# A two-layer graph network on one core: set-up and node counting in one stage, Pool's gathers of layer 0 written out, and the last stage's constant added by DVE

## The chip, the core and the metric

The kernel runs on one core of a Trainium2 chip. TensorE (PE) multiplies matrices into PSUM, VectorE (DVE) and ScalarE (ACT) work on rows of 128 partitions, GpSimd (Pool) issues the indirect DMAs, and SyncE (SP) issues most of the plain ones; ACT has a DMA queue of its own. The metric is the device time of one execution in microseconds (us). Lower is better.

## The reference

Node features x are 50000 x 256, and there are 12500 edges (src, dst, type), sorted by dst. All is f32.

```python
h = relu(layernorm(x))
for l in range(3):                                   # first sub-network
    e = relu((h[dst] - h[src]) @ thetas[l].T + h[src] @ phis[l].T)
    agg = segment_max(e, src, 50000); agg = where(agg < -1e30, 0, agg)
    h = relu((agg - mean(agg, 0)) * rsqrt(var(agg, 0) + 1e-5) * gammas[l] + betas[l])
x = x + h
h = relu(layernorm(x))                               # second sub-network
m = clifford(h[src] * rel[type], msg_w, msg_b) * sigmoid(rel[type] @ gate_w.T + gate_b)
m = m * max(deg_src[src] * deg_dst[dst], 1) ** -0.5
x = x + clifford(h + segment_sum(m, dst, 50000), upd_w, upd_b)
```

`clifford` is a 256 x 256 linear layer whose matrix is put together from four 64 x 64 blades with signs, and a bias. A node that is no edge's src has the same row c = relu(const) in every layer, so that x + c is all that the first sub-network gives it.

## The kernel before

Edges are padded to 100 tiles of 128; a chunk is two tiles (50 chunks). The program is a row of stages (`run(...)`), and between two stages all engines meet at a barrier. Inside a stage each engine has its own list of instructions, in program order, and engines wait for one another on semaphores. `staged` writes a software pipeline with a hardware loop over rounds of slots; `steps` writes the same pipeline out in full, one instruction after the other.

**Set-up** (`setup`, lines 224 to 410). SP loads the three edge lists (six DMAs, L275, L276), then six weight matrices (L284), 32 blades (L288), the relation table (L290) and 17 small rows and columns (L291 to L298). DVE makes the ids into floats (L312), PE turns them, DVE splits them into high and low part (`m.hl`, L326), subtracts the weights (L341) when `w_in` has come, negates blades (L346) when `c_in` has come, copies turned weights out of PSUM (L351), takes the biases (L357, after `b_in`) and the four gate products (L365).

**Counting** (`count_nodes`). For each of 100 tiles DVE writes four one-hot matrices (L436, L440) by comparing an iota with `m.hl`, and PE adds their products up (L480, L482). Then DVE makes prefix sums and a node table (L446 to L467), and SP stores it (L503). ACT, which has nothing else to do here, issues 24 DMAs of 1000 rows each that copy the first 24000 rows of x to out (L497); the other 26000 rows follow in layer 0, one DMA for each chunk (L705).

**Layer 0** (`rank_and_layer0`). For each chunk Pool copies four index columns into small tiles `gi` (L573), waits for its own copies, issues four gathers of x rows (L579), and, five chunks behind, two scatters of finished rows into `m.sorted` (L586). This is a hardware loop with six slots. DVE takes the statistics of gathered rows (L606, L607), computes ranks and places; ACT normalises; PE turns and multiplies (L743, L752).

**First maxima, layers 1 and 2, last rows** follow; in these Pool's indirect DMAs are written out (L936, L1014).

**Last stage** (`nodes_and_messages`). 98 turns of 512 rows each. SP loads x + c rows or finished rows (`xs`, six buffers), four turns ahead. DVE adds the constant row `m.cb` (L1558), takes statistics (L1562, L1567) and scales (L1574, L1575), three turns ahead; ACT takes the root and normalises; PE turns h (L1484) and multiplies with the update matrix (L1494), after a bf16 product (L1491) that writes the constant and the bias, split in three parts, into the bank first; DVE adds bank and `xs` (L1580, `results`), and SP stores. The messages are woven into turns 3 to 87: DVE multiplies by relations (L1588) in turns 0 to 48, PE multiplies (L1513) and sums equal targets (L1526). Pool gathers for the messages and at the end adds their sums to out. The order within a turn is the list at lines 1531 to 1547 (PE) and 1607 to 1631 (DVE).

Of the kernel before, what the change touches and what calls it, by code (L numbers as in the profile page):

```python
# [4 lines left out]
F32 = mybir.dt.float32  # L5
# [10 lines left out]
L = 3  # L16
# [112 lines left out]
def program(nc, x, src, dst, typ, thetas, phis, gammas, betas, rel, msg_w, msg_b, upd_w, upd_b, gate_w, gate_b, out):  # L129
    ctx = ExitStack()  # L130
    with ctx:
# [76 lines left out]
        run(setup)  # L208
        run(count_nodes)
# [14 lines left out]
def setup(nc, m):  # L224

    sb, sem, ps = m.sb, m.sem, m.psum
    ids = sb("ids", [TILES, 3, P], I32)
    idf = sb("idf", [TILES, 3, P], F32)
    raw = m.big[:, 0:2 * 2 * L * D].rearrange("p (w l h k) -> p w l h k", w=2, l=L, h=2)
    cliff = m.big[:, 3072:3072 + 2 * 2 * D].rearrange("p (w h k) -> p w h k", w=2, h=2)  # L230
    relr = m.big[:, 4096:4096 + 4 * (D + 1)].rearrange("p (t k) -> p t k", t=4)
    rowb = m.big[:, 5200:5200 + 4 * D].rearrange("p (w k) -> p w k", w=4)
    bcol = m.big[:, 6300:6302]
    bcols = m.big[:, 6400:6400 + 2 * P].rearrange("p (h k) -> p h k", h=2)
    gz = m.big[:, 6700:6708]
    iotai = m.big[:, 7000:7000 + LO].bitcast(I32)
    idi = m.big[:, 8000:8000 + 6 * TILES].bitcast(I32).rearrange("p (w t) -> p w t", w=6)
    idc = m.big[:, 9000:9000 + 4 * TILES].rearrange("p (w t) -> p w t", w=4)
# [3 lines left out]
    kup_ready, msg_ps, gate_z, gate_s, rel_out, bc_ready = (sem(n) for n in ("kup_ready", "msg_ps", "gate_z", "gate_s", "rel_out", "bc_ready"))  # L242
    dve_own, pool_own = sem("dve_own0"), sem("pool_own0")
    top_ready, top_ps, dst_out = sem("top_ready"), sem("top_ps"), sem("dst_out")
    top = m.big[0:TILES, 9500:9501]
    tops = m.big[0:1, 9600:9600 + 4 * TILES].rearrange("p (w t) -> p w t", w=4)
    topi = m.big[0:1, 10100:10100 + TILES].bitcast(I32)
    NEG = {(0, 3), (1, 2), (2, 3)}
    BLOCK = [[0, 1, 2, 3], [1, 0, 3, 2], [2, 3, 0, 1], [3, 2, 1, 0]]

    with nc.Block() as block:
        @block.gpsimd
        def _(g):
# [15 lines left out]
            g.iota(iotai, pattern=[[1, LO]], base=0, channel_multiplier=0).then_inc(consts, 1)  # L269

        @block.sync
        def _(sp):
            sp.wait_ge(init, 1)
            for w, v in enumerate((m.src, m.dst, m.typ)):
                sp.dma_start(ids[0:LAST, w, :], v[0:LAST * P].rearrange("(t p) -> t p", p=P)).then_inc(ids_in, 16)  # L275
                sp.dma_start(ids[LAST:LAST + 1, w, 0:LASTN],  # L276
                             v[LAST * P:E].rearrange("(a p) -> a p", a=1)).then_inc(ids_in, 16)
# [25 lines left out]
            sp.wait_ge(dst_out, 16)  # L303

        @block.vector
        def _(v):
            chain = Chain(v, dve_own)
            v.wait_ge(consts, 1)
            v.tensor_copy(m.identb[:, :], m.ident[:, :])
            v.tensor_copy(m.iota[:, :], iotai)  # L310
            v.wait_ge(ids_in, 6 * 16)
            v.tensor_copy(idf[:, :, :], ids[:, :, :]).then_inc(idf_ready, 1)  # L312
            v.wait_ge(idf_ready, 1)
            v.tensor_reduce(top, idf[:, 1, :], mybir.AxisListType.X, ALU.max).then_inc(top_ready, 1)
# [15 lines left out]
            v.wait_ge(top_ps, 1)  # L330
            chain(v.tensor_copy(tops[:, 0, :], ps[0:1, 7, 0:TILES]))
            chain(v.tensor_copy(topi, tops[:, 0, :]))
            chain(v.tensor_scalar(topi, topi, 9, None, ALU.arith_shift_right))
            chain(v.tensor_copy(tops[:, 1, :], topi))
            chain(v.tensor_scalar(tops[:, 2, :], tops[:, 0, :], float(N - ROWS), float(TURNS - 1), ALU.is_ge, ALU.mult))
            chain(v.tensor_tensor(tops[:, 3, :], tops[:, 1, :], tops[:, 2, :], ALU.max))
            v.tensor_scalar(m.need[:, :], tops[:, 3, :], 1.0, None, ALU.add)

            v.wait_ge(w_in, 6 * 16)
            for l in range(L):  # L340
                v.tensor_sub(raw[:, 1, l, :, :], raw[:, 1, l, :, :], raw[:, 0, l, :, :]).then_inc(wd_ready, 1)  # L341
            v.wait_ge(c_in, 32 * 16)
            for a, b in sorted(NEG):
                s = 64 * (a % 2)
                blk = cliff[s:s + 64, :, a // 2, 64 * b:64 * b + 64]
                last = v.tensor_scalar(blk, blk, -1.0, None, ALU.mult)  # L346
            last.then_inc(cl_ready, 1)
            for n in range(2 * L):
                v.wait_ge(w_ps, n + 1)
                l, w = n // 2, n % 2  # L350
                v.tensor_copy(m.wt[:, l, w, :, :], ps[:, 2 + n % 2, :].rearrange("p (h k) -> p h k", h=2)).then_inc(w_used, 1)  # L351

            v.wait_ge(cl_ps, 1)
            v.tensor_copy(m.upd[:, :, :].rearrange("p h (c b) -> p h b c", b=4),
                          ps[:, 4, :].rearrange("p (h b c) -> p h b c", h=2, b=4)).then_inc(kup_ready, 1)
            v.wait_ge(b_in, 17 * 16)
            v.tensor_copy(m.updb[:, :].rearrange("p (c b) -> p b c", b=4), rowb[:, 2, :].rearrange("p (b c) -> p b c", b=4))  # L357
            v.tensor_copy(rowb[:, 1, :].rearrange("p (b c) -> p b c", b=4), rowb[:, 0, :].rearrange("p (c b) -> p b c", b=4))
            for h in range(2):
                last = v.tensor_scalar(bcols[:, h, :], m.ones[:, :], bcol[:, h:h + 1], None, ALU.mult)  # L360
            last.then_inc(bc_ready, 1)
            v.wait_ge(bc_ready, 1)
            v.wait_ge(r_in, 16)
            for t in range(4):
                chain(v.scalar_tensor_tensor(rowb[0:RT, 3, :], relr[0:RT, t, 0:D], 1.0, rowb[0:RT, 1, :], ALU.mult, ALU.mult,  # L365
                                             accum_out=gz[0:RT, 1 + t:2 + t]))
            v.engine_nop().then_inc(gate_z, 1)
            v.wait_ge(msg_ps, 1)
            v.tensor_copy(m.msg[:, :, :], ps[:, 5, :].rearrange("p (h k) -> p h k", h=2))
            chain(v.tensor_copy(m.msgb[:, :], ps[:, 6, 0:D]))  # L370

        @block.scalar
        def _(a):
            a.wait_ge(gate_z, 1)
            a.activation(relr[0:RT, :, D], gz[0:RT, 1:5], ACT.Sigmoid, bias=gz[0:RT, 0:1]).then_inc(gate_s, 1)

        @block.tensor
        def _(pe):
            pe.wait_ge(idf_ready, 1)
            for w in range(3):  # L380
                last = pe.transpose(ps[:, 0, w * P:w * P + TILES], idf[:, w, :], m.ident[0:TILES, 0:TILES])
            last.then_inc(id_ps, 1)
            pe.wait_ge(top_ready, 1)
            pe.transpose(ps[0:1, 7, 0:TILES], top, m.ident[0:TILES, 0:TILES]).then_inc(top_ps, 1)
            pe.wait_ge(wd_ready, L)
            for n in range(2 * L):
                l, w = n // 2, n % 2
                if n >= 2:
                    pe.wait_ge(w_used, n - 1)
                for kh in range(2):  # L390
                    for oh in range(2):
                        last = pe.transpose(ps[:, 2 + n % 2, kh * D + oh * P:kh * D + oh * P + P],
                                            raw[:, w, l, oh, kh * P:kh * P + P], m.ident[:, :])
# [1260 lines left out]
```

## Time and profile before

| | us |
|---|---|
| median of 3 runs | 2181.25 (2175.96 to 2181.59) |
| the profiled execution | 2187.35 |
| its span | 2185.6 |
| PE busy | 1713.6 (78%) |
| DVE busy | 1529.4 (70%) |
| Pool busy | 1254.4 (57%) |
| ACT busy | 1038.7 (48%) |

An engine's busy time is an average over stages that have different limits, so the stages have to be read one by one. Set-up runs from 0 to 56 us, counting to 151.8 us (its first one-hot starts at 56.36 us), layer 0 to about 606 us, and the last stage from 1446 us on. The turns of the last stage are cut at DVE's addition of the constant: turn 0's window starts at 1458.3 us, turn 20's at 1612.3, turn 50's at 1835.0 and turn 86's at 2102.4.

### The profile page before, as it was taken

The page shows a single profiled execution, that of the slowest core. Times are in us where ns is not written, and L with a number is a line of the kernel's source. Part 1 is how long each engine was busy: PE and PEld are TensorE (multiplying, and loading weights), DVE is VectorE, ACT ScalarE, POOL GpSimd, SP SyncE. Part 2 cuts the span into 40 slices and gives each one's busy share as a digit, 9 for nine tenths or more (in the row PEclk, how much of TensorE's full clock was granted, in tenths as well). Part 3 has the DMA queues.
Part 4 walks back from the last instruction along what each step waited for, and adds up shares of the span by engine and source line. Part 5 has one row for each costly group of instructions (what it writes and reads, how often), then busy time and mean ns, then how long its engine had stood idle before and what let it go on. Part 6 is the DMA issues. An engine that isn't in the chain of part 4 may idle for free. (4 is left out here: it accounts for less than half of the span.)

```text
span 2185.6 us, 36770 instructions
## 1 busy us (share of the span) xinstructions
PE 1713.6 (78%) x9170; PEld 1421.0 (65%) x9170; DVE 1529.4 (70%) x4923; ACT 1038.7 (48%) x2746; POOL 1254.4 (57%) x1337
## 2 busy tenths in 40 slices
PE   2748777877645497988979755548999999999995
PEld 1427666666523386777867554437888888888884
DVE  3978878877758633774457677767888887777773
ACT  0005444444336661668246556644455555555553
POOL 0017777777657677667766455657775555545412
PEclk9979999899855598999999989979999999999998
DMA  2956766666654255884589657746676766777753
GB/s 67 319 175 198 218 210 207 214 208 212 199 106 103 66 152 110 97 94 94 155 98 95 91 168 225 231 165 213 211 245 227 232 211 178 190 188 187 191 176 111
DMA packets 200270, 373.64 MB, mean 171 GB/s; under 512 B 54492, under 2 KB 138510, under 8 KB 198970
## 3 DMA queue, kind: packets, MB, share of 16 engines
q0 software_dynamic: 65600, 127.71, 29.1%
q1 hardware_dynamic: 132186, 193.36, 28.3%
q10 hardware_dynamic: 2368, 51.20, 7.2%
q8 instruction: 51, 0.84, 0.2%
q14 instruction: 65, 0.53, 0.1%
HBM read 231.20 MB, written 196.67 MB: 196 GB/s over the span
## 5 line engine op out<-in xcount | busy, mean ns | idle before, releaser
L1494 PE MATMUL banks<-upd,wt 128*128 128x256 f32 x1568 | 373.1, 381 | 0.0
L1494 PEld LDWEIGHTS banks<-upd,wt 128*128 128x128 f32 x1568 | 300.0, 191 | 44.0 <-issue 0.3
L1421 POOL DMA_INDIRECT out<-big,first_dst x100 | 160.2, 1602 | 220.5 <-issue 122.0
L1014 POOL DMA_INDIRECT own_rows<-projected,pidx x200 | 189.0, 945 | 92.5 <-PE banks L1088 41.5
L936 POOL DMA_INDIRECT meta<-node_table,gidx x200 | 192.7, 963 | 70.3 <-issue 60.6
L1580 DVE TENSOR_TENSOR xs<-banks,xs 128x512 f32<-128x512 f32 x196 | 134.7, 687 | 98.5 <-PE banks L1494 98.2
L1433 ACT ACTIVATE h_m<-h_m,nmr_m,rstd_m 128x256 f32<-128x256 f32 x392 | 202.4, 593 | 0.4 <-DVE nmr_m L1575 0.4
L1079 PE MATMUL banks<-big,wt 128*128 (+1 forms) x800 | 192.5, 383 | 0.0
L1036 ACT ACTIVATE big<-summed_l 128x256 f32 (+1 forms) x200 | 81.5, 409 | 222.6 <-DVE summed_l L1128 222.6
L752 PE MATMUL banks<-wt,hT 128*128 128x256 f32 x800 | 186.8, 387 | 0.0
L1120 DVE TENSOR_TENSOR_SCAN maxima_l<-reset,maxima_l,banks 128x256 f32<-128x256 f32 (+1 forms) x200 | 138.5, 734 | 58.0 <-PE banks L1088 56.6
L1067 PE MATMUL banks<-wt,big 128*128 128x256 f32 x800 | 175.7, 383 | 0.0
L1442 ACT ACTIVATE wt<-banks 128x512 f32<-128x512 f32 x196 | 114.1, 592 | 116.6 <-PE banks L1484 116.5
L1067 PEld LDWEIGHTS banks<-wt,big 128*128 128x128 f32 x800 | 154.2, 193 | 21.7
L1079 PEld LDWEIGHTS banks<-big,wt 128*128 128x128 f32 x800 | 153.5, 192 | 21.3
L752 PEld LDWEIGHTS banks<-wt,hT 128*128 128x128 f32 x800 | 150.9, 194 | 19.0
L1197 POOL DMA_INDIRECT out<-base_x,last_src x100 | 98.4, 984 | 97.4 <-DVE base_x L1290 68.8
L743 PE MATMUL banks<-ident,h 128*128 128x128 f32 x400 | 67.7, 324 | 105.1 <-ACT h L688 105.1
L1484 PE MATMUL banks<-ident,h_m 128*128 128x128 f32 x784 | 120.5, 277 | 31.0 <-ACT h_m L1433 31.0
L1114 DVE COPY own_rows<-banks 128x512 f32<-128x512 f32 x100 | 69.2, 692 | 106.6 <-PE banks L1067 106.6
L1409 POOL DMA_INDIRECT rel_m<-rel_table,gidx x100 | 97.4, 974 | 72.3 <-DVE big L1588 49.1
L1562 DVE BATCH_NORM_STATS2 stats_m<-h_m 128x6 f32<-128x256 f32 x392 | 136.8, 411 | 0.1
(269 smaller groups left out, 4027.6 us busy)
## 6 DMA issues: line engine op xcount, KB each, us to landing
xs<-out SPq DMA_DIRECT2D x98, 512.0 KB, 5.2
out<-xs SPq DMA_DIRECT2D x98, 512.0 KB, 3.3
out<-in_x ACTq DMA_DIRECT2D x50, 520.0 KB
projected<-own_rows SPq DMA_DIRECT2D x100, 256.0 KB, 2.2
out<-in_x ACTq DMA_DIRECT2D x24, 1000.0 KB
rows_f<-sorted_edges SPq DMA_DIRECT2D x50, 256.0 KB
same<-sorted_edges SPq DMA_DIRECT2D x50, 256.0 KB, 3.5
projected<-hrow SPq DMA_DIRECT2D x50, 256.0 KB, 2.2
```

The costliest lines, as they stand in the source:

```text
L752: last = pe.matmul(ps[:, 2, u * D:u * D + D], hT[:, n, u * P:u * P + P], m.wt[:, 0, n // 2, n % 2, :], start=(n == 0), stop=(n == 3))
L936: g.indirect_dma_start(out=to[:, t, :], out_offset=None, in_=m.node_table, in_offset=bass.IndirectOffsetOnAxis(ap=m.gidx[:, end, t:t + 1], ...
L1014: g.indirect_dma_start(out=rows[:, 2 * q + u, :], out_offset=None, in_=m.projected, in_offset=bass.IndirectOffsetOnAxis(ap=m.pidx[:, 2 * c ...
L1067: last = pe.matmul(ps[:, q, u * D:u * D + D], m.feat[:, kh, at_u:at_u + P], m.wt[:, l, 0, kh, :], start=(kh == 0), stop=(kh == 1))
L1079: last = pe.matmul(ps[:, SLOTS + q, h * CW:h * CW + CW], m.wt[:, l, 1, kh, h * P:h * P + P], m.feat[:, kh, at(c)], start=False, stop=True, ...
L1120: last = v.tensor_tensor_scan(maxima[:, q % 2, h, :], m.reset[:, bass.ds(c * CW, CW)], ps[:, q, h * CW:h * CW + CW], maxima[:, 1 - q % 2, ...
L1421: g.indirect_dma_start(out=m.out, out_offset=bass.IndirectOffsetOnAxis(ap=m.first_dst[:, t:t + 1], axis=0), in_=rows[:, t, :], in_offset=N ...
L1433: last = a.activation(row, row, ACT.Relu, bias=nmr[:, c % 2, n:n + 1], scale=rstd[:, c % 2, n:n + 1])
L1484: last = pe.transpose(ps[:, b, n * D + kh * P:n * D + kh * P + P], h[:, c % 3, 2 * b + n, kh * P:kh * P + P], m.ident[:, :])
L1494: last = pe.matmul(ps[:, 2 + b, n * D:n * D + D], hT[:, c % 2, 2 * b + n, kh * P:kh * P + P], m.upd[:, kh, :], start=False, stop=True, ski ...
L1562: last = v.bn_stats(stats[:, n, :], h[:, c % 3, n, :])
L1580: v.tensor_tensor(half, ps[:, 2 + b, :].rearrange("p (g k) -> p g k", g=2), half, ALU.add).then_inc(res_ready, 1)
```

## The change

Four things are changed.

1. `setup` and `count_nodes` become one stage, `ids_weights_and_counts`. One-hots of 40 tiles are made right after the ids; then come DVE's part in the weights, blades and gate products; then the other 60 tiles. PE turns the weights after its 48th tile. ACT takes over copies out of PSUM and the biases, loads one of the three edge lists, and issues the 24 copies of x as soon as the edge lists have come. SP's list of weight loads keeps its order. The weights have buffers of their own, so that the one-hots in `m.big` don't overwrite them. The bf16 copies of the prefix sums are made after the table.
2. In layer 0 Pool's loop is written out with `steps`; the gathers take their indices from `m.gidx` itself, so that the `gi` copies and the wait for them are gone. The 12 small memsets go from Pool to DVE.
3. In the last stage PE's product L1491 is gone. DVE adds `m.cbb`, the constant plus the bias, to `xs` in place (`add_bias`, 128 x 1024 f32) at the end of each turn, three turns ahead, and `results` waits for it.
4. `m.cb` is one row instead of two, read twice through an access pattern with a step of zero (`repeated`).

```diff
-        run(setup)
-        run(count_nodes)
+        run(ids_weights_and_counts)
...
-        m.cb = sb("cb", [P, 2, D], F32)
+        m.cb = sb("cb", [P, D], F32)
+        m.cbb = sb("cbb", [P, D], F32)
...
-def setup(nc, m):
+def ids_weights_and_counts(nc, m):
...
+    raw = sb("raw", [P, 2, L, 2, D], F32)
+    cliff = sb("cliff", [P, 2, 2, D], F32)
...
+    DVE_SPLIT, PE_SPLIT = 40, 48
...
+    def load_ids(eng, w, v):
+        eng.wait_ge(init, 1)
+        eng.dma_start(ids[0:LAST, w, :], v[0:LAST * P].rearrange("(t p) -> t p", p=P)).then_inc(ids_in, 16)
+        eng.dma_start(ids[LAST:LAST + 1, w, 0:LASTN], v[LAST * P:E].rearrange("(a p) -> a p", a=1)).then_inc(ids_in, 16)
...
         @block.sync
         def _(sp):
+            load_ids(sp, 0, m.src)
+            load_ids(sp, 2, m.typ)
             sp.wait_ge(ids_in, 6 * 16)
...
             sp.dma_start(m.rel_table.rearrange("(t p) k -> p t k", p=RT), relr[0:RT, :, :]).then_inc(rel_out, 16)
+            sp.wait_ge(table_ready, 1)
+            for h in range(2):
+                sp.dma_start(m.node_table.rearrange("(h p k) w -> h p (k w)", h=2, p=P)[h],
+                             table[:, h, :, :].rearrange("p k w -> p (k w)")).then_inc(table_out, 16)
...
         @block.vector
...
+            def hots(t, q, turn):
...
+            staged(v, DVE_SPLIT, DS, (0, hots))
+
+            v.tensor_copy(m.srcf[:, :], pid[:, 0, :])
+            v.tensor_copy(m.numbers[:, :, :].rearrange("p t w -> p w t"), pid)
+            chain(v.tensor_copy(idc[:, 0:3, :], pid))
...
             v.wait_ge(w_in, 6 * 16)
             for l in range(L):
                 v.tensor_sub(raw[:, 1, l, :, :], raw[:, 1, l, :, :], raw[:, 0, l, :, :]).then_inc(wd_ready, 1)
             v.wait_ge(c_in, 32 * 16)
...
             last.then_inc(cl_ready, 1)
-            for n in range(2 * L):
-                v.wait_ge(w_ps, n + 1)
...
+            v.wait_ge(gate_row, 1)
             v.wait_ge(r_in, 16)
             for t in range(4):
...
+            staged(v, TILES - DVE_SPLIT, DS, (0, lambda t, q, turn: hots(t + DVE_SPLIT, q, turn)))
...
+        @block.scalar
+        def _(a):
+            load_ids(a, 1, m.dst)
+            a.wait_ge(ids_in, 6 * 16)
+            for k in range(EARLY):
+                part = slice(k * COPY_EARLY, (k + 1) * COPY_EARLY)
+                a.dma_start(m.out[part, :], m.x[part, :]).then_inc(m.copied, 16)
+            a.wait_ge(b_in, 17 * 16)
+            a.activation(m.updb[:, :].rearrange("p (c b) -> p b c", b=4), rowb[:, 2, :].rearrange("p (b c) -> p b c", b=4), ACT.Copy)
+            a.activation(rowb[:, 1, :].rearrange("p (b c) -> p b c", b=4), rowb[:, 0, :].rearrange("p (c b) -> p b c", b=4),
+                         ACT.Copy).then_inc(gate_row, 1)
...
+            for n in range(2 * L):
+                a.wait_ge(w_ps, n + 1)
...
         @block.tensor
...
+            staged(pe, PE_SPLIT, DS, (0, count))
+            pe.wait_ge(wd_ready, L)
+            for n in range(2 * L):
...
+            staged(pe, TILES - PE_SPLIT, DS, (0, lambda t, q, turn: count(t + PE_SPLIT, q, turn)))
...
 def rank_and_layer0(nc, m):
...
-            for j in range(TS):
-                g.memset(row[j][:, C_META:SW], 0.0)
-
-            def gather(c, q, turn):
-                g.wait_ge(scattered[q], turn * 32)
-                for u in range(2):
-                    last = g.tensor_copy(gi[2 * q + u][:, :], m.gidx[:, 0:2, bass.ds(c * 2 + u, 1)].rearrange("p w a -> p (w a)"))
-                last.then_inc(idx_ready, 1)
-                g.wait_ge(idx_ready, c + 1)
-                settle(g, m)
...
+            def gather(c):
+
+                q = c % SLOTS
+                if c >= SLOTS:
+                    g.wait_ge(scattered[q], c // SLOTS * 32)
+                for u in range(2):
+                    t, j = 2 * c + u, 2 * q + u
                     for w, to in enumerate((row[j][:, C_X:C_X + D], xd[j][:, :])):
                         g.indirect_dma_start(out=to, out_offset=None, in_=m.x,
+                                             in_offset=bass.IndirectOffsetOnAxis(ap=m.gidx[:, w, t:t + 1], axis=0)).then_inc(gathered[q], 16)
...
-            staged(g, CHUNKS, SLOTS, (0, scatter), (5, gather))
+            steps(CHUNKS, (0, scatter), (5, gather))
...
+def repeated(t, times):
+
+    row = t[:, :]
+    return bass.AP(tensor=row.tensor, offset=row.offset, ap=[row.ap[0], [0, times], row.ap[1]])
...
+            v.tensor_copy(m.cb[:, :], ps[:, 6, 0:D])
+            v.tensor_tensor(m.cbb[:, :], ps[:, 6, 0:D], m.updb[:, :], ALU.add)
...
-                pe.matmul(ps[:, 2 + b, :].rearrange("p (g k) -> p g k", g=2), m.pick[:, :], twice, start=True, stop=True)
                 for n in range(2):
                     for kh in range(2):
                         last = pe.matmul(ps[:, 2 + b, n * D:n * D + D], hT[:, c % 2, 2 * b + n, kh * P:kh * P + P], m.upd[:, kh, :],
-                                         start=False, stop=True, skip_group_check=True)
+                                         start=(kh == 0), stop=(kh == 1))
...
+            def add_bias(c):
+
+                v.wait_ge(row_ready, c + 1)
+                v.tensor_tensor(xs[:, c % XS, :, :], xs[:, c % XS, :, :], repeated(m.cbb, 4), ALU.add).then_inc(bias_ready, 1)
...
             def results(c, b):
                 v.wait_ge(out_ps, 2 * c + b + 1)
+                v.wait_ge(bias_ready, c + 1)
...
                     v.wait_ge(stats_ready, s + 4)
                     aggregate(s + 3)
+                    add_bias(s + 3)
```

## Rows read from the trace of the kernel before

**Rows 1.** Stretches: busy time of each engine (instructions), TensorE clock, DMA share.

```profile
0.00:56.30 56.30, 12.37 (x44) 9.48 (x44) 16.84 (x53) 1.58 (x2) 3.12 (x15) 0.93 0.26 65
56.30:135.90 79.60, 64.37 (x406) 32.68 (x406) 78.55 (x401) 0.00 (x0) 0.00 (x0) 0.97 0.95 309
151.80:606.00 454.20, 340.17 (x2004) 285.85 (x2004) 347.27 (x1555) 198.10 (x401) 318.06 (x412) 0.89 0.66 204
1458.30:1612.30 154.00, 144.69 (x751) 123.59 (x750) 122.67 (x383) 75.32 (x162) 117.74 (x119) 0.98 0.66 210
1612.30:1835.00 222.70, 220.66 (x1168) 191.30 (x1167) 185.91 (x585) 118.24 (x246) 132.35 (x125) 1.00 0.70 222
1835.00:2102.40 267.40, 265.98 (x1408) 230.76 (x1407) 190.18 (x592) 143.11 (x295) 120.60 (x76) 1.00 0.73 185
2102.40:2150.00 47.60, 47.60 (x260) 41.62 (x259) 40.06 (x128) 31.40 (x67) 6.77 (x4) 1.00 0.65 208
```

**Rows 2.** Timeline of the set-up: start, length, engine, line, operation, [idle before].

```profile
5.19 2.12 SPq L276 DMA_DIRECT2D ids<-in_edge_type  x1
10.65 0.36 DVE L312 CAST idf<-ids 100x384 f32<-100x384 int32 x1 [6.22 <-DMA ids<-in_edge_type]
...
14.61 0.21 DVE L326 CAST hl<-big 128x100 f32<-128x100 int32 x1
...
36.38 0.69 DVE L346 TENSOR_SCALAR big<-big 64x128 f32<-64x128 f32 x3 [15.39 <-DMA big<-in_L_gnn_upd_w]
...
45.50 0.40 DVE L357 COPY updb<-big 128x256 f32<-128x256 f32 x1 [2.30 <-DMA bet<-in_L_gnn_betas]
...
56.36 0.29 DVE L436 TENSOR_SCALAR big<-iota,hl 128x256 bf16<-128x256 bf16 x1 [3.41 <-PEq L205]
```

**Rows 3.** DMA queues from 57 to 129 us: packets, MB, share of 16 engines.

```profile
q10 hardware_dynamic: 720, 23.55, 100.1%
```

**Rows 4.** DMA packets from 180.6 to 181.5 us, in layer 0 beside a copy.

```profile
DMA packets 0, 0.00 MB, mean 0 GB/s; under 512 B 0, under 2 KB 0, under 8 KB 0
```

**Rows 5.** Last stage: a gather's issue; queues, 1708.15 to 1709.35, 1709.40 to 1710.30.

```profile
1706.93 0.94 POOL L1409 DMA_INDIRECT rel_m<-rel_table,gidx  x1 [0.30 <-issue]
...
q1 hardware_dynamic: 101, 0.41, 102.9%
...
q0 software_dynamic: 15, 0.06, 50.6%
```

**Rows 6.** Timeline of Pool in layer 0, one chunk of two tiles.

```profile
360.99 0.31 POOL L573 COPY gi<-gidx 128x2 int32 x2
362.16 1.00 POOL L579 DMA_INDIRECT row<-in_x,gi  x1 [0.86 <-POOL gi L573]
...
367.23 1.00 POOL L586 DMA_INDIRECT sorted_edges<-row,place  x1 [0.30 <-issue]
...
369.52 0.31 POOL L573 COPY gi<-gidx 128x2 int32 x2
```

**Rows 7.** Groups by line, layer 0, DVE: busy us, mean ns; idle before.

```profile
L606 DVE BATCH_NORM_STATS2 stats<-xd 128x6 f32<-128x256 f32 x68 | 28.4, 418 | 52.0 <-DMA xd<-in_x,gi 52.0
L606 DVE BATCH_NORM_STATS2 stats<-same 128x6 f32<-128x256 f32 x32 | 13.4, 418 | 15.9 <-DMA same<-in_x,gi 15.9
L617 DVE RECIPROCAL rstd<-std 128x4 f32<-128x4 f32 x50 | 8.9, 178 | 18.8 <-ACT std L701 18.8
```

**Rows 8.** Costliest groups of the page: Pool's indirect DMAs that are written out.

```profile
L1014 POOL DMA_INDIRECT own_rows<-projected,pidx x200 | 189.0, 945 | 92.5 <-PE banks L1088 41.5
```

**Rows 9.** Timeline of the last stage, one half turn: TensorE and two DVE additions.

```profile
1702.58 0.38 PE L1491 MATMUL banks<-terms,pick 128*128 128x512 bf16 x1
1702.79 1.89 PE L1494 MATMUL banks<-upd,wt 128*128 128x256 f32 x8
...
1708.06 1.29 DVE L1558 TENSOR_TENSOR h_m<-xs,cb 128x512 f32<-128x512 f32 x2
```

**Rows 10.** Groups by line of DVE in the last stage, from 1500 us on.

```profile
L1574 DVE RECIPROCAL rstd_m<-std_m 128x4 f32<-128x4 f32 x90 | 16.0, 178 | 32.8 <-ACT std_m L1446 32.4 <-issue 0.4
```

More of the change, by code:

```diff
@@ L228, in setup @@
     idf = sb("idf", [TILES, 3, P], F32)
[L229 to L235, printed above, removed]
@@ L303, in _ @@
             sp.wait_ge(dst_out, 16)
+            sp.wait_ge(table_out, 32)
         @block.vector
@@ L356, in _ @@
[L356 to L362, printed above, removed]
+            v.wait_ge(gate_row, 1)
@@ L471, in _ @@
             pe.sem_inc(hots_used.sem, hots_used.ahead)
+            pe.wait_ge(consts, 1)
             for n in range(4):
                 pe.matmul(ps[:, n, 0:LO], m.zerob[:, 0:P], m.zerob[:, :], start=True, stop=True)
+            pe.wait_ge(idf_ready, 1)
+            for w in range(3):
+                last = pe.transpose(ps[:, 7, w * P:w * P + TILES], idf[:, w, :], m.ident[0:TILES, 0:TILES])
+            last.then_inc(id_ps, 1)
             def count(t, q, turn):
@@ L484, in count @@
                 last.then_inc(hots_used.sem, 1)
-            staged(pe, TILES, DS, (0, count))
-            pe.matmul(ps[:, 5, 0:1], m.ones[:, :], m.ones[:, 0:1], start=True, stop=True).then_inc(cnt_ps, 1)
-            pe.wait_ge(tot_ready, 1)
-            pe.matmul(ps[:, 4, 0:2], m.before[:, :], incl[:, :, LO - 1], start=True, stop=False)
-            pe.matmul(ps[:, 4, 1:2], m.ones[:, :], incl[:, 0, LO - 1:LO], start=False, stop=True).then_inc(off_ps, 1)
-        @block.scalar
-        def _(a):
-            for k in range(EARLY):
-                part = slice(k * COPY_EARLY, (k + 1) * COPY_EARLY)
-                a.dma_start(m.out[part, :], m.x[part, :]).then_inc(m.copied, 16)
@@ new lines, in _ @@
+            pe.wait_ge(cl_ready, 1)
+            pe.wait_ge(w_used, 2 * L)
+            for kh in range(2):
+                for oh in range(2):
+                    last = pe.transpose(ps[:, 4, kh * D + oh * P:kh * D + oh * P + P],
+                                        cliff[:, 1, oh, kh * P:kh * P + P], m.ident[:, :])
+            last.then_inc(cl_ps, 1)
+            pe.wait_ge(top_ready, 1)
+            pe.transpose(ps[0:1, 7, 400:400 + TILES], top[:, :], m.ident[0:TILES, 0:TILES]).then_inc(top_ps, 1)
@@ L508, in rank_and_layer0 @@
+            pe.wait_ge(bc_ready, 1)
+            for kh in range(2):
+                for mh in range(2):
+                    pe.matmul(ps[:, 5, kh * D:kh * D + D], cliff[:, 0, mh, kh * P:kh * P + P], m.upd[:, mh, :],
+                              start=(mh == 0), stop=(mh == 1))
+            for mh in range(2):
+                last = pe.matmul(ps[:, 4, 0:D], bcols[:, mh, :], m.upd[:, mh, :], start=(mh == 0), stop=(mh == 1))
+            last.then_inc(msg_ps, 1)
 def rank_and_layer0(nc, m):
@@ L597, in _ @@
             v.sem_inc(compared.sem, compared.ahead)
+            for j in range(TS):
+                v.memset(row[j][:, C_META:SW], 0.0)
             v.memset(first_to[:, 0:GW - P], 1.0)
@@ L1474, in _ @@
         def _(pe):
-            row = m.terms[:, 1, :]
-            twice = bass.AP(tensor=row.tensor, offset=row.offset, ap=[row.ap[0], [0, 2], row.ap[1]])
             def turn_h(c, b):
```

233 lines of the change are left out of this document (98 added, 135 removed).

## The prediction, made before the changed kernel ran

> **What bounds the kernel now.** I read the stretches first, stage by stage, then the timelines of the stages that the change touches, then the DMA view, since the change moves 24 MB of copies. The stretches [rows 1] show four regimes. Up to 56.3 us no engine works even a third of the time: the set-up waits for loads. In the counting stage DVE is busy in 78.6 of 79.6 us and the DMA engines in 0.95 of the time, with copies that nobody waits for. In layer 0 DVE is busy in 76% and PE in 75%, and neither is the bound: Pool issues indirect DMAs without a pause [rows 6], and DVE waits for their landing, 52.0 + 15.9 us over the stage [rows 7]. In the last stage PE is the bound: busy in 220.7 of 222.7 us in turns 20 to 50 and in 266.0 of 267.4 us in turns 50 to 86, where DVE works 185.9 and 190.2 us.
>
> **Part 1, set-up and counting in one stage.** What goes: the edge lists come earlier, since ACT issues one of three; SP's last list ended at 7.31 us and the floats followed at 10.65 [rows 2]. Two of six issues less put that at about 8.2 us, a gain of 2.4. The one-hots then start about 3 us later, at 11.2 (from 10.65 to the last piece of `m.hl` at 14.8 it is 4.2 now, with four operations more), instead of 56.36. One tile costs 79.6 us / 100 = 0.79 us of DVE [rows 1]; 40 tiles end at 42.8. The other copies, the maximum and the three subtractions are some 4 us of DVE: 46.8.
>
> Now DVE waits for `c_in`, and ACT, for DVE's sake, for `b_in`. Behind these waits stand 60 tiles on DVE, PE's counts, the table, SP's store of it and the barrier: all of this is on the path. Before, these loads came at 36.3 and 45.5 us, with the DMA engines otherwise idle [rows 2]. After, the 24 copies stand in ACT's queue from about 9 us on. In the counting stage 720 packets took all 16 engines for 72 us; half of them are the 4-byte ends, so that it is 360 of 64 KB, one per copy and engine, 3.2 us each and 77 us for 24 [rows 3]. The loads' end has two bounds. If the copies do not hold them up, they end about 43 us (45.5 less 2.4), and DVE does not wait. If they do, they end at the latest when all is done: 9.5 + 77 + the set-up's own 0.26 x 56.3 = 14.6 us of DMA work [rows 1], 101 us.
>
> Which end is nearer is read from two places. Where copies of layer 0 hold the engines, no packet of any queue starts for 0.9 us, though two gathers have been issued [rows 4]: a long packet is not interrupted. And in the last stage a gather issued at 1706.93 gets nothing between 1708.15 and 1709.35, while 101 packets of SP's queue start; right behind them both queues start packets [rows 5]. I read this as turns: an engine serves one DMA's share from one queue, then one from the other. SP has 58 DMAs before `b_in` is full (2 stores, 6 matrices, 32 blades, 1 table, 17 small), and for each share served a copy of 3.2 us goes first, until the 24 copies are used up. The 6 matrices are through after 8 turns (9.5 + 8 x 3.2 + some 4 of their own = 39 us, in time for DVE), but only 16 blades by the end of the copies. So I take the late end: `c_in` about 93, `b_in` 99, ACT's two copies 1 us, DVE's four products 2 us: 102. Then 60 x 0.79 = 47.4 to 149.5, and the tail from the end of counting to the next stage as now (151.8 - 135.9 = 15.9, less 1 for the bf16 copies made later): 164.4. That is 13 us later than 151.8 [rows 1]; with a little for PE's turning of weights between tiles 48 and 49 (at most 2, since eight slots are ahead) I take **+14**. The other end: DVE goes on at 49.5, counts to 97 and the stage ends at 112 to 113, **-39**.
>
> The Trainium skill, page "DMA: Bandwidth & Descriptors", section "Queues, rings and completion order", says that each DMA engine goes round the queues that have work and drains one whole packet from one before it switches. By that rule the sum would be the +14 above; a rule of equal bytes would give nearly the -39, and no row here shows a long queue of copies beside SP's loads.
>
> **Part 2, Pool in layer 0.** A chunk takes Pool 369.52 - 360.99 = 8.53 us [rows 6]: two index copies 0.31, their wait 0.86, and six indirect DMAs. Without copies and wait the first gather follows the last scatter by the 0.30 us that stands before every other DMA: 8.53 - 0.31 - 0.86 + 0.30 = 7.66. Indirect DMAs that are written out, with indices from a wide tile, take 945 ns in the layers, no more than the loop's 0.95 to 1.00 [rows 8]. Next in line is DVE: 347.3 us busy [rows 1] and 18.8 of waiting for the root [rows 7] are 366 / 50 = 7.3 us a chunk, 7.5 with its short gaps. It stays just under 7.66, so Pool remains the bound; the 12 memsets it takes over cost it under 1 us before any gather has landed. 50 x 0.87 = 43.5, and I take **-43**. Bounds: -48 (Pool's memsets gone and everything hidden) and 0, if a written-out DMA should need the time saved.
>
> **Part 3, the last stage.** PE loses L1491. Its record is 0.38 us, but the next product starts 0.21 us after it [rows 9], so a turn loses 2 x 0.21 = 0.42 us of PE. DVE gains one addition of 1024 columns a turn. Not in the trace; two of 512 take 1.29 us together [rows 9], and less one small operation's 0.18 [rows 10] it is 1.1. I take 1.2. The addition stands between the last aggregate and the next reciprocal, where DVE now idles 32.8 us / 90 = 0.36 us a turn for ACT's root [rows 10]. This wait is filled, and the net price is 0.84 us. The new wait in `results` is for an addition made three turns earlier on the same engine; nothing queues behind it. The constant read with a step of zero has the same number of elements, and I cost it at nothing.
>
> By stretches [rows 1]: turns 20 to 50: DVE 185.9 + 30 x 1.2 = 222, with small gaps 225; PE 222.7 - 12.6 = 210. DVE becomes the bound: +2, and as two nearly full engines meet, +5. Turns 50 to 86: PE 267.4 - 15.1 = 252, DVE 190.2 + 43.2 = 233: PE stays the bound, -15, I take -13. Turns 0 to 20: DVE 122.7 + 24 = 147, PE 145.6 + its waits: -2. The three turns ahead of turn 0 are DVE's: +2.5. From turn 86 on ten turns take 47.6 us, 4.76 each with PE busy throughout, and DVE grows from 40.1 to 52 less what it hides: +4. Sum **-4**. Bounds: -12 (all of it overlaps) and +17 (1.28 each, the root's wait not filled).
>
> **Sum.** 2187.35 + 14 - 43 - 4 = 2154.4 us for the profiled execution. This one lies 6.1 us above the median 2181.25, so I predict 2148 us.
>
> **The rivals.**
>
> *The loads are not held up.* Then part 1 is -39: 2148 - 53 = 2095. For it: SP's loads are small (0.26 of the DMA time in 56 us), and if an engine empties all that stands in SP's ring in its turn, they are through by 45 to 50. Against it: the pattern of rows 5. In between, if several shares go in one turn: loads at 60 to 85 us, 2105 to 2138.
>
> *Pool's time is not in the copies.* If a written-out indirect DMA with its wait takes 1.42 us instead of 1.26, or DVE needs 8.5 us once nothing else holds it, part 2 is worth nothing: 2191. Against it: rows 8, and the 68 us that DVE waits for gathers.
>
> *Slower: the addition costs DVE much more than its elements say.* All stretches from turn 0 on are 691.7 us with DVE busy in 538.9, about 549 with gaps. With 95 additions of x us DVE needs 549 + 95 x; it cancels the gain of 33 us and more from x = 1.9. At twice the row's time, 2.58 us (the step of zero, or both operands and the result in one memory, read at half rate), the last stage is 794, the whole 2250. Against it: L1558 adds from the same memory at the plain rate.
>
> **How the numbers follow.** Forecast 0.52 (2136 to 2162 by its own bounds), in between 0.15, not held up 0.20, Pool no faster 0.06, the dear addition 0.04, others 0.03. The range 2092 to 2166 takes in the first three. From no change I can tell 0.3%, 6.5 us: faster 0.87, same 0.04, slower 0.09.
>
> **What would show it.** Layer 0 starts at about 166 us, with DVE idle for some 45 us before the blades' negation, and the copies' DMA share at 1.0 from 9 to 95 us; a start at 113 makes part 1 wrong. Pool's scatter-to-scatter period is 7.66 us and DVE's wait for gathers falls to a few us; a period over 8 makes part 2 wrong. The addition's mean is about 1.2 us, the idle time before the reciprocal is gone, PE has pauses in turns 20 to 50 and none in 50 to 86. A slower last stage by over 15 us makes part 3 wrong.

## The result, and the profile after

The changed kernel takes 2166.7 us (median of 16 runs, 2155.2 to 2177.9). The kernel before took 2179.3 us beside it (16 runs, 2176.0 to 2186.1). The ratio is 0.9941, with a 95% interval of 0.9926 to 0.9956: faster by 12.6 us, 0.6%, where I had forecast 33 us less (2148) and a range up to 2166. The profiled execution took 2166.23 us.

Stage by stage, in the two profiled executions: layer 0 starts 31.4 us later (183.22 against 151.79, forecast +14), lasts 48.0 us less (409.0 against 457.0, forecast -43), and the last stage lasts 0.5 us less (742.5 against 743.0, forecast -4). The stages between, whose code is untouched or nearly so, are together 4.1 us shorter; the profiled execution before lies 8.1 us above its own median, which fits this.

The stretches after, with the columns of [rows 1]. The first three are the merged stage, the fourth layer 0, the last four turns 0 to 20, 20 to 50, 50 to 86 and on to 96.

```profile
13.75:45.50 31.75, 25.41 (x158) 13.33 (x159) 31.75 (x162) 1.28 (x1) 0.00 (x0) 1.00 0.98 333
45.50:120.40 74.90, 0.48 (x4) 0.19 (x3) 5.71 (x21) 1.65 (x4) 0.00 (x0) 0.53 0.66 212
120.40:170.00 49.60, 39.35 (x271) 23.83 (x271) 48.60 (x242) 5.97 (x9) 0.00 (x0) 0.96 0.04 11
183.20:589.00 405.80, 322.37 (x2004) 273.43 (x2004) 344.43 (x1567) 198.05 (x401) 302.51 (x300) 0.94 0.77 229
1439.90:1603.30 163.40, 140.45 (x708) 119.43 (x708) 142.89 (x404) 76.74 (x162) 127.26 (x119) 0.95 0.62 200
1603.30:1825.20 221.90, 210.78 (x1110) 183.54 (x1109) 215.21 (x616) 116.81 (x246) 141.34 (x122) 0.99 0.70 222
1825.20:2081.20 256.00, 250.86 (x1334) 219.47 (x1333) 226.13 (x627) 142.79 (x296) 130.13 (x77) 1.00 0.75 192
2081.20:2128.00 46.80, 44.25 (x228) 36.31 (x227) 46.37 (x129) 30.13 (x63) 8.73 (x6) 1.00 0.65 201
```

The second line is the loss: 74.9 us in which DVE works 5.7 and PE 0.5. The first and third are the one-hots of 40 and 60 tiles, at the rate of before. The timeline shows what the hole waits for; the lines of SP, DVE and ACT stand in order of time, and answer to those of [rows 2].

```profile
14.26 1.80 SPq L301 DMA_DIRECT2D raw<-in_L_gnn_thetas  x1
16.11 25.28 SPq L301 DMA_DIRECT2D raw<-in_L_gnn_phis  x1
41.42 54.80 SPq L305 DMA_DIRECT2D cliff<-in_L_gnn_msg_w  x16
91.92 1.89 DVE L370 TENSOR_TENSOR raw<-raw 128x512 f32<-128x512 f32 x3 [44.98 <-DMA raw<-in_L_gnn_phis]
...
96.27 10.19 SPq L305 DMA_DIRECT2D cliff<-in_L_gnn_upd_w  x16
106.50 0.49 SPq L307 DMA_DIRECT2D relr<-in_L_gnn_relation_emb  x1
...
107.96 0.69 DVE L375 TENSOR_SCALAR cliff<-cliff 64x128 f32<-64x128 f32 x3 [14.14 <-DMA cliff<-in_L_gnn_upd_w]
...
114.94 0.43 SPq L315 DMA_DIRECT2D bet<-in_L_gnn_betas  x1
117.41 0.65 ACT L427 ACTIVATE updb<-rowb 128x256 f32<-128x256 f32 x1 [89.83 <-DMA bet<-in_L_gnn_betas]
...
118.51 0.43 DVE L380 SCALAR_TENSOR_TENSOR rowb<-relr,rowb 125x256 f32<-125x256 f32 x1 [9.85 <-ACT rowb L428]
```

The six matrices came at 91.9 us; by the end of the copies I had counted on these and 16 blades. And SP was not ahead with its list: issuing its sixth matrix took it 25.28 us instead of 0.5, and the first 16 blades 54.80 instead of 10.19. When the last packets of the copies ran, from 86 to 89 us, SP was at its fifth blade of 32. The 46 issues that were left, about 0.6 us each with the gap behind it, set the rest, and the last load came at 117.4, not at 99.

SP's list of issues already set the loads' end before, with no copy beside it. From 10.64 to 43.72 us SP issued one load after the other without a pause, and the last load came at 45.5 [rows 2]. Two lines of SP in the kernel before, 16 blades and the last row:

```profile
14.40 10.15 SPq L288 DMA_DIRECT2D big<-in_L_gnn_msg_w  x16
...
43.29 0.43 SPq L298 DMA_DIRECT2D bet<-in_L_gnn_betas  x1
```

The DMA queues from 24 to 64 us (columns as in [rows 3]; q10 holds ACT's copies, q1 SP's loads):

```profile
q10 hardware_dynamic: 416, 13.31, 96.8%
q1 hardware_dynamic: 415, 0.41, 4.5%
```

The two queues got through the same number of packets, 416 and 415. One of SP's is a row of 1 KB, or the 4-byte end of a load; one of the copies' is 64 KB, or its end of 4 bytes. Equal counts alone would also come of long turns of equal length, say 16 packets of one queue and then 16 of the other. The single records rule this out. Where no other engine's packets fall between, they alternate: a row starts at 25.560 us, the end of a copy at 25.602, a row at 25.608, the next 64 KB at 25.650. So a turn is one packet, one descriptor of the DMA, and the long one takes some 3 us.

Pool in layer 0, one chunk, from its first scatter to the next chunk's, answers to [rows 6]:

```profile
360.12 1.00 POOL L579 DMA_INDIRECT sorted_edges<-row,place  x1 [0.30 <-issue]
361.43 0.99 POOL L579 DMA_INDIRECT sorted_edges<-row,place  x1 [0.31 <-issue]
362.72 1.00 POOL L572 DMA_INDIRECT row<-in_x,gidx  x1 [0.30 <-issue]
...
367.82 1.00 POOL L579 DMA_INDIRECT sorted_edges<-row,place  x1 [0.30 <-issue]
```

Copies and wait are gone: 367.82 - 360.12 = 7.70 us, where it was 8.53. DVE's wait for the gathers is down to 24 us, where I had expected a few us (columns as in [rows 7]):

```profile
L601 DVE BATCH_NORM_STATS2 stats<-xd 128x6 f32<-128x256 f32 x68 | 28.3, 416 | 20.1 <-DMA xd<-in_x,gidx 20.1
...
L601 DVE BATCH_NORM_STATS2 stats<-same 128x6 f32<-128x256 f32 x32 | 13.3, 415 | 4.0 <-DMA same<-in_x,gidx 4.0
```

DVE in the last stage from 1500 us on, answering to [rows 10]: the addition and the reciprocal behind it.

```profile
L1560 DVE TENSOR_TENSOR xs<-xs,cbb 128x1024 f32<-128x1024 f32 x88 | 105.0, 1193 | 0.0
...
L1576 DVE RECIPROCAL rstd_m<-std_m 128x4 f32<-128x4 f32 x88 | 14.9, 170 | 0.0
```

### The profile page after: what moved, and what is told of

It is laid out like the page before. It is cut to its first block and busy times, and to the rows that moved or that the text cites. A ratio compares the mean times of both kernels' runs of the same rounds, so it can differ in the third digit from the quotient of the medians.

```text
span 2164.5 us, 36221 instructions
## 1 busy us (share of the span) xinstructions
PE 1659.1 (77%) x8974; PEld 1384.4 (64%) x8974; DVE 1615.1 (75%) x5020; ACT 1046.5 (48%) x2760; POOL 1276.3 (59%) x1225
## 5 line engine op out<-in xcount | busy, mean ns | idle before, releaser
L1491 PE MATMUL banks<-upd,wt 128*128 128x256 f32 x1568 | 374.7, 382 | 2.3 <-DVE xs L1583 1.6
L1491 PEld LDWEIGHTS banks<-upd,wt 128*128 128x128 f32 x1568 | 289.6, 192 | 39.3 <-issue 4.8
L1422 POOL DMA_INDIRECT out<-big,first_dst x100 | 168.8, 1688 | 198.8 <-issue 118.3
L931 POOL DMA_INDIRECT meta<-node_table,gidx x200 | 197.8, 989 | 70.3 <-issue 60.6
L572 POOL DMA_INDIRECT row<-in_x,gidx x68 | 69.1, 1016 | 200.5 <-issue 200.5
L1583 DVE TENSOR_TENSOR xs<-banks,xs 128x512 f32<-128x512 f32 x196 | 134.1, 684 | 42.3 <-PE banks L1491 42.0
L1447 ACT ACTIVATE std_m<-mv_m,eps 128x4 f32<-128x4 f32 x98 | 29.1, 297 | 250.6 <-DVE mv_m L1569 250.6
L1410 POOL DMA_INDIRECT rel_m<-rel_table,gidx x100 | 110.2, 1102 | 61.6 <-DVE big L1591 38.7
## 6 DMA issues: line engine op xcount, KB each, us to landing
projected<-own_rows SPq DMA_DIRECT2D x100, 256.0 KB, 2.2
rows_f<-sorted_edges SPq DMA_DIRECT2D x50, 256.0 KB
same<-sorted_edges SPq DMA_DIRECT2D x50, 256.0 KB, 3.5
projected<-hrow SPq DMA_DIRECT2D x50, 256.0 KB, 2.5
```

What stands on the lines that cost most here:

```text
L931: g.indirect_dma_start(out=to[:, t, :], out_offset=None, in_=m.node_table, in_offset=bass.IndirectOffsetOnAxis(ap=m.gidx[:, end, t:t + 1], ...
L1410: g.indirect_dma_start(out=rel[:, j % LD, u, :], out_offset=None, in_=m.rel_table, in_offset=bass.IndirectOffsetOnAxis(ap=m.gidx[:, 2, t:t ...
L1422: g.indirect_dma_start(out=m.out, out_offset=bass.IndirectOffsetOnAxis(ap=m.first_dst[:, t:t + 1], axis=0), in_=rows[:, t, :], in_offset=N ...
L1491: last = pe.matmul(ps[:, 2 + b, n * D:n * D + D], hT[:, c % 2, 2 * b + n, kh * P:kh * P + P], m.upd[:, kh, :], start=(kh == 0), stop=(kh = ...
L1583: v.tensor_tensor(half, ps[:, 2 + b, :].rearrange("p (g k) -> p g k", g=2), half, ALU.add).then_inc(res_ready, 1)
```

## The experiments

My theories after the result. For part 1: an engine serves the two queues by turns of one descriptor, so that a descriptor of 64 KB goes in front of every second row of SP's. For part 3: turns 0 to 20 gave away what turns 50 to 86 won (163.4 against 154.0 us, and 256.0 against 267.4 [rows 1]). The rivals stand in the expectations. Every run had the kernel before timed beside it (2176.6 to 2180.1 us).

**The three parts, one at a time.** First, set-up and counting as before, in the changed kernel (the diffs show the lines that matter):

```diff
-        run(ids_weights_and_counts)
+        run(setup)
+        run(count_nodes)
...
```

> The changed kernel with set-up and counting as two stages again, as before (parts 2 and 3 of the change stay). Theory 1 (the merged stage loses about 31 us, as the profiled execution says): layer 0 starts at about 152 us instead of 183, and the median falls from 2167 to about 2135. Rival (the stage really costs the +14 that I forecast, and the rest of what is missing was lost in parts 2 and 3): 2150 to 2153.

Measured 2126.6 us, ratio 0.9760 (0.9729 to 0.9791), 8 us below what theory 1 expected. Layer 0 starts at 152.2. Against the changed kernel that makes part 1 dearer still, 40 us, of which the stage shows 31. Most of the rest stands in `last_rows`, which no part of this edit touches. First the changed kernel's stretch, then this run's:

```profile
1228.60:1422.00 193.40, 98.71 (x652) 87.01 (x652) 132.68 (x430) 113.83 (x253) 98.57 (x100) 0.89 0.63 195
```

```profile
1196.30:1383.00 186.70, 92.02 (x652) 80.00 (x652) 132.67 (x430) 113.84 (x253) 98.43 (x100) 0.93 0.65 202
```

The mean granted TensorE clock is 0.93 here and 0.89 there. In the profiled executions of this study the stretch takes 186.6 to 198.1 us, whatever the edit. So I count 31 us for part 1, and whether the other 9 belong to it stays open.

Then Pool's loop alone, in the kernel before (all of part 2: the `gi` copies are gone and the memsets are DVE's):

```diff
...
-            staged(g, CHUNKS, SLOTS, (0, scatter), (5, gather))
+            steps(CHUNKS, (0, scatter), (5, gather))
...
```

> The kernel before with nothing but Pool's loop of layer 0 written out (part 2 alone). Theory 1: part 2 is worth what layer 0 lost in the profiled execution, 44 to 48 us, so 2131 to 2135, with Pool's period at 7.7 to 7.9 us and DVE's wait for gathers below 30 us. Rival (part of layer 0's gain is only there because layer 0 starts with copies and store already settled, or only because the profiled execution before was a long one): 2140 or more.

Measured 2139.3 us, ratio 0.9809 (0.9778 to 0.9839): -40.8 against the 2180.1 beside it. This lies between the theories. Layer 0 shows 411.2 us against 457.0, with a period of 7.94 us and 23 us of waiting for gathers. The forecast of -43 lies within the interval (-35 to -48).

Then the last stage as before, in the changed kernel:

```diff
...
-                    add_bias(s + 3)
...
+                pe.matmul(ps[:, 2 + b, :].rearrange("p (g k) -> p g k", g=2), m.pick[:, :], twice, start=True, stop=True)
...
```

> The changed kernel with the last stage (and the constant's preparation) as before: PE adds constant and bias again, DVE does not. Theory 1: part 3 is worth nothing, because what turns 50 to 86 gain (11 us) turns 0 to 20 lose (9 us): 2164 to 2170, turns 0 to 20 back at about 154 us with Pool's relation lookups at about 0.97 us instead of 1.10, turns 50 to 86 back at about 267. Rival A (the forecast: part 3 gains 4): 2171. Rival B (the long turns 0 to 20 have another cause than the addition): they stay at about 163 us, and the time rises by about 11 to 2178.

Measured 2169.0 us, ratio 0.9951 (0.9934 to 0.9968): part 3 is worth 2.3 beside part 1, too little to tell from nothing. Turns 0 to 20 are back at 155.5 us and turns 50 to 86 at 267.4: theory 1, and rival B is out. Along this path the medians add up: -40.8 for part 2, +29.6 for part 1 (2169.0 - 2139.3), -2.3 for part 3: -13.5, where -12.6 was measured. Another path gives other shares: with part 2 but without part 1, part 3 is worth -12.7 (2126.6 - 2139.3), of which the last stage shows 5.4 and `last_rows` 7.6 (186.7 against 194.3). The two paths differ by 10 us, most of it in `last_rows` again, and why stays open.

**Copies behind the loads.** 16 copies, issued when the biases are in; layer 0 copies more.

```diff
-EARLY = 24
+EARLY = 16
...
             last.then_inc(bc_ready, 1)
+            for k in range(EARLY):
+                part = slice(k * COPY_EARLY, (k + 1) * COPY_EARLY)
+                a.dma_start(m.out[part, :], m.x[part, :]).then_inc(m.copied, 16)
```

> The changed kernel with 16 copies of 1000 rows instead of 24, issued by ACT behind its wait for the biases and its work on them; layer 0's copies grow from 520 to 680 rows with each chunk. Theory 1 (the copies alone hold up SP's loads): b_in full at about 45 us, DVE's blades not waited for, layer 0 starts at 112 to 120 us, 65 us earlier than in the changed kernel; the bigger copies of layer 0 cost 0 to 10 us there: 2098 to 2112. Rival (the loads are late because SP's own list of issues is slow, or the merged order itself is long): layer 0 still starts after 150 us, and the time is above 2133.

Measured 2095.0 us, ratio 0.9617 (0.9587 to 0.9648), 3 us below the expected range. DVE's timeline has no wait for a load any more:

```profile
46.74 1.89 DVE L370 TENSOR_TENSOR raw<-raw 128x512 f32<-128x512 f32 x3
48.54 0.68 DVE L375 TENSOR_SCALAR cliff<-cliff 64x128 f32<-64x128 f32 x3
49.15 0.41 DVE L380 SCALAR_TENSOR_TENSOR rowb<-relr,rowb 125x256 f32<-125x256 f32 x1
```

Layer 0 starts at 113.50 us, 69.7 earlier than in the changed kernel, and takes 411.4. The copies alone held up the loads, and merging by itself gains what the prediction's other end said (112 to 113). Layer 0 even takes all 50 MB without much harm:

```diff
-EARLY = 24
+EARLY = 0
```

> The changed kernel without any copy in the merged stage; layer 0 copies 1000 rows with each chunk instead of 520. Theory 1 (the copies are the whole cause of the late loads): layer 0 starts at 110 to 114 us, as with the late copies; layer 0's DMA engines go from a share of 0.77 to some 0.95, so that it takes 415 to 440 us: 2095 to 2125. Rival (copies in layer 0 are free, whatever their size): 409 to 412 us, 2090 to 2094.

Measured 2098.3 us, ratio 0.9636 (0.9615 to 0.9658); its stretch of layer 0, columns as in [rows 1]:

```profile
113.80:530.70 416.90, 323.79 (x2004) 274.63 (x2004) 344.66 (x1567) 198.00 (x401) 302.32 (x301) 0.93 0.87 281
```

Layer 0 starts at 113.75, and copies of 1000 rows instead of 520 cost it some 8 us, at the low end of what I expected; the DMA engines' share is 0.87, not 0.95.

With all 24 copies late, they run past the table's store:

```diff
-EARLY = 16
+EARLY = 24
```

> The run with late copies, but all 24 of them, so that they run until about 46 + 77 = 123 us, past the node table's store; layer 0's copies are 520 rows again. Theory 1 (turns of one descriptor: the table's 16 descriptors of an engine are served two with each copy): the store, issued at about 105 us, lands about when the copies end, layer 0 starts at 120 to 128 us instead of 113.5 and takes about 409 instead of 411: 2099 to 2108. Rival (a short store beside copies is not held up): layer 0 starts at 113 to 115, 2092 to 2095.

Measured 2108.9 us, ratio 0.9691 (0.9668 to 0.9714). The DMA issues (the page's part 6; the last number is from issue to landing), in this run from 100 to 132 us, and in the run with 16 from 100 to 114:

```profile
node_table<-same SPq DMA_DIRECT2D x2, 512.0 KB, 11.8
```

```profile
node_table<-same SPq DMA_DIRECT2D x2, 512.0 KB, 3.1
```

Beside copies the same store takes 11.8 us instead of 3.1. It was also issued 6 us later (114.7 against 108.4), so that layer 0 starts at 131.6, 3.6 past my bounds; ACT comes to the weights 4 us later (62.6 against 58.6), behind its 24th issue, which may be most of the 6.

**Small copies.** The same 24 MB early, as four times as many DMAs.

```diff
-EARLY = 24
-COPY_EARLY = 1000
+EARLY = 96
+COPY_EARLY = 250
```

> The changed kernel with the same 24 MB copied at the same place, but as 96 DMAs of 250 rows (16 KB per engine) instead of 24 of 1000 rows (64 KB). Theory 1 (an engine serves one descriptor of the copies, then one of SP's, and the 4-byte end of a copy counts as one): SP gets two descriptors per some 0.85 us instead of per 3.4 us, so the six matrices (96 descriptors of an engine and 6 ends) are in at 50 to 60 us instead of 92, the blades near the end of the copies, about 100 instead of 108, b_in at about 108 instead of 117; layer 0 starts at 170 to 176 us, and the time is 2154 to 2160. Rival A (an engine serves one DMA's whole share in turn, as the prediction had it): the matrices are in at 20 to 30 us, all 58 loads at about 85, layer 0 starts at about 150. Rival B (what counts is the bytes that wait in front): nothing moves, 183 us and 2167.

Measured 2155.8 us, ratio 0.9890 (0.9860 to 0.9919). The queues from 28 to 60 us, then DVE and ACT:

```profile
q10 hardware_dynamic: 1244, 9.95, 91.9%
q1 hardware_dynamic: 1244, 0.59, 8.0%
```

```profile
46.95 1.89 DVE L370 TENSOR_TENSOR raw<-raw 128x512 f32<-128x512 f32 x3
...
103.49 0.69 DVE L375 TENSOR_SCALAR cliff<-cliff 64x128 f32<-64x128 f32 x3 [54.66 <-DMA cliff<-in_L_gnn_upd_w]
...
111.49 0.65 ACT L427 ACTIVATE updb<-rowb 128x256 f32<-128x256 f32 x1 [35.82 <-DMA bet<-in_L_gnn_betas]
```

One for one again, 1244 and 1244, at a quarter of the size. The matrices were in when DVE came for them at 46.95, somewhat before my 50 to 60; the blades came at 103.5 and layer 0 started at 177.6, near theory 1 (1.6 us past its bounds). Rival A (whole DMAs by turns; b_in at 85) is out, and so is B: the same bytes stood in front, and 45 us of waiting for the matrices went.

**Who is slowed in turns 0 to 20.** With the 16 late copies, PE adds the constant up to turn 19, DVE from turn 20 on:

```diff
...
-                    add_bias(s + 3)
+                    if s + 3 >= BY_PE:
+                        add_bias(s + 3)
```

DVE adds three turns ahead, so that three additions, for turns 20 to 22, still stand in the last three of turns 0 to 20.

> The run with 16 late copies, and in the last stage PE adds constant and bias (as before) in turns 0 to 19, DVE from turn 20 on. Theory 1 (beside DVE's addition Pool's indirect DMAs take longer, and Pool is the bound in turns 0 to 20): turns 0 to 20 take 154 to 157 us again instead of 162.5, the three turns ahead of turn 0 take 12.3 instead of 14.2, and turns 50 to 86 stay at 256; the last stage gets 8 to 10 us shorter, 2085 to 2087. Rival (what is gained in turns 0 to 20 is lost at the change-over or in turns 20 to 50): 2092 to 2098.

Measured 2089.7 us, ratio 0.9608 (0.9586 to 0.9630). In the profiles turns 0 to 20 go from 162.5 to 155.5, as expected, and the last stage from 740.0 to 732.5, a little less than expected. The run with 16 late copies, then this one:

```profile
1371.20:1533.70 162.50, 142.25 (x713) 121.58 (x712) 142.88 (x404) 76.70 (x162) 126.34 (x119) 0.95 0.64 200
```

```profile
1367.10:1522.60 155.50, 144.16 (x753) 123.95 (x752) 125.51 (x386) 76.61 (x163) 119.69 (x117) 0.97 0.65 208
```

In the medians it is 5.3 us, or 1.8 against the kernel before beside each, and the intervals overlap. By its median it is the fastest version here, but not clear of the one with 16 late copies. Last, other work for DVE in the addition's place:

```diff
...
+                    else:
+                        for n in range(3):
+                            v.bn_stats(junk[:, n, :], xs[:, (s + 3) % XS, n, :])
```

> The run in which PE adds the constant in turns 0 to 19, but with DVE work put where the addition stood in those turns: three statistics of a 256-column row into a tile that nobody reads (about 1.05 us a turn, near the addition's 1.19, but with one operand in SBUF instead of two). Theory 1 (what slows Pool's indirect DMAs is an instruction of DVE that reads two operands from SBUF): turns 0 to 20 take 154 to 158 us, and the relation lookups 0.97 to 1.03 us. Rival (DVE's time itself is what counts, by moving everything in the turn): turns 0 to 20 take 161 us or more, with lookups at 1.08 us or more.

One execution, 2090.8 us. Pool's relation lookups in turns 0 to 20 (count, busy, mean ns, idle before), in the kernel before, with the addition (the run with 16 late copies), and in this run:

```profile
L1409 POOL DMA_INDIRECT rel_m<-rel_table,gidx x41 | 39.8, 971 | 12.5 <-issue 11.3 <-DVE big L1588 1.2
```

```profile
L1410 POOL DMA_INDIRECT rel_m<-rel_table,gidx x41 | 45.5, 1110 | 12.5 <-issue 11.3 <-DVE big L1591 1.2
```

```profile
L1412 POOL DMA_INDIRECT rel_m<-rel_table,gidx x41 | 40.9, 998 | 12.5 <-issue 11.9 <-DVE big L1600 0.6
```

The stretch itself, columns as in [rows 1]:

```profile
1373.70:1527.90 154.20, 144.53 (x753) 123.63 (x752) 140.29 (x438) 76.80 (x162) 118.07 (x119) 0.98 0.66 212
```

DVE is as busy as with the addition (140.3 us of 154.2, where it was 142.9 of 162.5), yet the stretch is as short as before and Pool nearly as quick. So it isn't DVE's time that Pool feels, but what the addition does in SBUF. Whether that is its second operand or its wide result, this run doesn't tell: statistics read one operand and also write little.

The trace of the changed kernel tells, and the means hide it. Here one lookup starts beside `results` (L1583), which writes as wide a result but reads one of its operands from PSUM, and the next beside the addition (L1560):

```profile
1524.95 0.68 DVE L1583 TENSOR_TENSOR xs<-banks,xs 128x512 f32<-128x512 f32 x1
1525.19 0.96 POOL L1410 DMA_INDIRECT rel_m<-rel_table,gidx  x1 [0.30 <-DVE big L1591]
...
1525.84 1.19 DVE L1560 TENSOR_TENSOR xs<-xs,cbb 128x1024 f32<-128x1024 f32 x1
...
1526.45 1.41 POOL L1410 DMA_INDIRECT rel_m<-rel_table,gidx  x1 [0.30 <-issue]
```

The second lookup ends 0.83 us after the addition. So do all 15 indirect DMAs that start, in turns 0 to 20, with more than 0.13 us of an addition to go: they end 0.82 to 0.84 us after it, and take 1.09 to 1.70 us. The ten that start beside `results` take 0.95 to 0.96, as do the 64 that start beside no instruction with two operands in SBUF. So it is the second operand in SBUF and not the wide result, and Pool's DMA is not slowed a little but waits for the rest of the addition. Against 0.955 us each, these 15 DMAs lose 7.1 us of the 9.4 that turns 0 to 20 got longer. DVE's older addition of the constant (L1558 before, L1555 after), with both operands in SBUF too and before without a step of zero, does the same to 19 and 20 DMAs of this stretch (they end 0.81 to 0.83 us after it).

The Trainium skill, page "SBUF — State Buffer", section "Who interferes with whom", says that a DVE instruction with two inputs in SBUF contends with a GpSimd instruction that reads SBUF, and one with a single input outside the two-port modes does not. These traces agree with it: 1.09 to 1.70 us beside the addition, 0.95 to 0.96 beside `results`, 0.95 beside the statistics of the last run.

## Why the prediction was wrong

**The step that failed** is in part 1: "The 6 matrices are through after 8 turns (9.5 + 8 x 3.2 + some 4 of their own = 39 us, in time for DVE), but only 16 blades by the end of the copies", and from it "`c_in` about 93, `b_in` 99". That the copies hold up the loads was right, and the late end was the right end. Its size was off: b_in came at 117.4, 18 us later, and layer 0 started at 183.2 instead of 166, 17 later. The turn is not one DMA's share but one descriptor. A matrix is 16 rows of 1 KB on an engine and an end; served two with each copy, as the equal counts show, it takes more than eight copies and not one. Only 672 rows, two and a half matrices, got through before the last packet of the copies started, and no blade, and SP's issuing stood still besides. I had read the turn out of [rows 5], a gather beside SP's queue; that reading did not carry over to two queues with long rows of descriptors, and what held that gather stays open. And I called the late end "at the latest when all is done", adding up DMA work. But SP's list of issues, and not the 14.6 us of DMA work, had set the loads' end before (33 us without a pause, from 10.64 to 43.72), and 46 issues of SP at 0.6 us, 28 us, now stood behind the copies and were not in the sum.

The page "DMA: Bandwidth & Descriptors" of the Trainium skill, section "Queues, rings and completion order", cited in the prediction, lets an engine drain a whole packet of several descriptors from one queue before it switches. Here it was one descriptor, 416 against 415 and 1244 against 1244, and in the single records one of each queue by turns; the measurement decides.

A smaller term failed too: the edge lists came no earlier (10.81 us against 10.65, where I had taken 2.4 off). DVE's wait for the matrices hides it.

**Part 2 was right.** The period fell from 8.75 to 7.91 us in the middle of the stage (median), and 7.68 at best, where I had 7.66; a third of the periods are over 8, which I had called wrong, but the step between the medians, 0.84, is the 0.87 that I subtracted. DVE's wait for gathers fell from 68 to 24 us, not to a few. -43 was forecast; -40.8 (alone, in medians) and -48.0 (profiled executions) came.

**Part 3 had the right sum by luck.** -4 was forecast, and -0.5 to -5.4 came in the stage, pair by pair of profiles. The addition's mean, 1.193 us, the reciprocal's idle time gone, the net -11 of turns 50 to 86 (forecast -13) and the +2 of the three turns ahead (forecast +2.5) were right or near. Three terms were not, and they cancel: turns 0 to 20 lost 9.4 where I had -2, but turns 20 to 50 gained 0.8 where I had a loss of 5, and from turn 86 to the end nothing changed (83.2 us in both) where I had +4. In turns 0 to 20 I had looked for PE's and DVE's busy time and not asked who sets the pace; it is Pool, whose 119 indirect DMAs follow one another without a pause but for 0.3 us each, and which waits for the addition when it meets one.

**The sum.** Of the 20 us that are missing, part 1 has 16 by the medians along the path and 17 by the stage. No rival came true: the loads were held up longer than in any of them. The slower rival (the addition) was rightly rated low.

## What to carry to other kernels

Count descriptors, not bytes, when a bulk copy shares the DMA engines with loads that someone waits for: each small descriptor pays for a long one, and the issuing engine stalls too. Put the copy behind the loads, or into a stage with room; here that alone took 72 us off the changed kernel. Where a stretch has an engine with nothing but issue gaps between its DMAs, that engine is the bound, whatever the busy shares say. And where a mean has moved a little, look at single instructions: here most stayed as they were and a few waited long.

## What the runs showed of the hardware

- Two DMA queues with work got equal numbers of packets, 64 KB or 16 KB beside 1 KB or 256 bytes (416 to 415, 1244 to 1244), one by one in turn (25.560 to 25.650 us), and a 4-byte end of a copy counted as one.
- SP's issuing of a load, 0.4 to 0.8 us in the kernel before, took up to 25.28 us while its earlier descriptors stood waiting.
- An indirect DMA of Pool that started while DVE's f32 addition of two SBUF operands ran ended 0.82 to 0.84 us after it (1.09 to 1.70 us in all), and took 0.94 to 0.96 beside an addition with one operand in PSUM, or beside statistics.
